# A two-sided feature network: joined VectorE instructions, fewer first transfers, later parameters

**Profiler page.** How to read it: one execution, slowest core, us unless ns; L and a number is a source line. 1 busy time by engine, 2 the same in 40 slices (tenths; PEclk the granted TensorE clock), 3 DMA queues, 4 the chain that set the end, 5 groups by cost and what they waited for, 6 DMA issues and landing times.

```text
span 119.6 us, 1372 instructions
## 1 busy us (share of the span) xinstructions
PE 113.3 (95%) x512; PEld 89.5 (75%) x512; DVE 104.1 (87%) x130; ACT 65.8 (55%) x65; POOL 8.9 (7%) x23
## 2 busy tenths in 40 slices
PE   6999999999899899989999999999999998999983
PEld 2588868886788588858888888888888886888740
DVE  0457589899999999999999999999999999992861
ACT  4556588769338905995279338905971795200000
POOL 7992000000000000000000000000000000000000
PEclk9999999999999999999999999999999999999999
DMA  3989999999996958787999786858680000000000
GB/s 90 295 294 330 394 421 426 420 404 414 418 346 202 317 152 307 205 289 189 298 379 279 211 260 188 318 156 322 192 296 5 0 0 0 0 0 0 5 0 1
DMA packets 7582, 26.39 MB, mean 221 GB/s; under 512 B 1280, under 2 KB 2056, under 8 KB 7576
## 3 DMA queue, kind: packets, MB, share of 16 engines
q1 hardware_dynamic: 7064, 26.22, 62.6%
q0 software_dynamic: 512, 0.09, 0.6%
HBM read 26.30 MB, written 0.00 MB: 220 GB/s over the span
## 4 chain that ended last, share of the span: by engine, by line
DVE 62%; PE 14%; DMA 13%; issue 5%; SPq 3%; ACT 1%; DVEq 0%
DVE low L247 30%; DMA raw<-packed 13%; DVE sums L258 12%; DVE sums_low L302 12%; PE acc L349 9%; DVE sums L264 7%; SPq L188 3%; DVE clipped L323 1%; PE acc L390 1%; PE p L392 1%; PE p L390 1%; PE p L391 1%; ACT high L220 1%; DVE clipped L326 0%; PE p L469 0%
## 5 line engine op out<-in xcount | busy, mean ns | idle before, releaser
L247 DVE TENSOR_TENSOR low<-raw,high 128x1280 fp32r<-128x1280 f32 (+3 forms) x49 | 55.1, 1164 | 7.6 <-ACT high L220 7.4
L220 ACT ACTIVATE high<-raw 128x1280 fp32r<-128x1280 f32 (+3 forms) x49 | 46.7, 1005 | 7.4 <-DMA raw<-packed 7.1
L349 PE MATMUL acc<-high 128*128 128x512 f32 (+1 forms) x106 | 33.8, 395 | 0.4 <-ACT high L220 0.2
L349 PE MATMUL acc<-high,low 128*128 128x512 f32 (+1 forms) x106 | 33.3, 390 | 0.0
L238 ACT ACTIVATE sums_high<-sums 128x1024 fp32r<-128x1024 f32 (+1 forms) x14 | 17.9, 1277 | 27.0 <-DVE sums L264 17.3
L349 PE MATMUL acc<-low,high 128*128 128x512 f32 (+1 forms) x106 | 32.1, 385 | 0.0
L349 PEld LDWEIGHTS acc<-high 128*128 128x128 f32 x106 | 20.3, 195 | 5.6 <-ACT high L220 1.2
L349 PEld LDWEIGHTS acc<-high,low 128*128 128x128 f32 x106 | 20.2, 193 | 4.0
L349 PEld LDWEIGHTS acc<-low,high 128*128 128x128 f32 x106 | 19.6, 188 | 4.0
L302 DVE TENSOR_TENSOR sums_low<-sums,sums_high 128x1024 fp32r<-128x1024 f32 (+1 forms) x14 | 20.2, 1483 | 0.0
L264 DVE TENSOR_TENSOR sums<-raw 128x1024 f32<-128x1024 f32 x7 | 8.5, 1218 | 0.4 <-DMA raw<-packed 0.4
(11 more groups left out here) (59 smaller groups left out, 74.3 us busy)
## 6 DMA issues: line engine op xcount, KB each, us to landing
raw<-packed SPq DMA_DIRECT2D x36, 640.0 KB, 5.5
raw<-packed SPq DMA_DIRECT2D x7, 256.0 KB, 4.8
raw<-packed SPq DMA_DIRECT2D x6, 128.0 KB, 3.0
w_sb<-w1t POOLq DMA_DIRECT2D x1, 64.0 KB, 3.3
w_diag<-w2t POOLq DMA_DIRECT2D x4, 4.0 KB, 4.7
w_diag<-w3t POOLq DMA_DIRECT2D x4, 0.1 KB, 5.0
b_col<-b POOLq DMA_DIRECT2D x4, 0.1 KB, 5.1
stm_sb<-side_to_move POOLq DMA_DIRECT2D x1, 2.0 KB, 3.1
```

What stands on the lines that cost most here:

```text
L220: nc.scalar.activation(high[:, s, cols], raw[:, s, cols], ACT.Copy).then_inc(high_ready, 1)
L247: nc.vector.tensor_tensor(low[:, s, cols], raw[:, s, cols], high[:, s, cols].bitcast(f32), ALU.subtract).then_inc(low_ready, 1)
L349: return nc.tensor.matmul(acc[side * HB + hb][:, cols], w[:, s, hb * P:(hb + 1) * P], x[:, s, start + cols.start:start + cols.stop], start ...
```

**Timings so far.**

| | before |
|---|---|
| median of 3 runs | 121.45 us (121.05 to 122.28) |
| the profiled execution's own time | 121.4 us |
| its span | 119.6 us |
| granted TensorE clock | 0.999 of full |
| TensorE (PE) busy | 113.3 us, 95% |
| VectorE (DVE) busy | 104.1 us, 87%, 130 instructions |
| ScalarE (ACT) busy | 65.8 us, 55% |
| chain that ended last, by engine | DVE 62%, PE 14%, DMA 13% |
| DMA | 26.39 MB, mean 221 GB/s |

**Reference program.**

```python
B, IN, H = 512, 5120, 256
wh = jnp.clip(white_features @ W_ft.T, 0.0, 1.0)   # (512, 5120) @ (5120, 256)
bh = jnp.clip(black_features @ W_ft.T, 0.0, 1.0)
x = jnp.concatenate([wh, bh], axis=1)
x = jax.nn.relu(x @ W1.T + b1)                     # W1 (32, 512)
x = jax.nn.relu(x @ W2.T + b2)                     # W2 (32, 32)
evaluation = x @ W3.T + b3                         # W3 (1, 32)
return evaluation * side_to_move[:, None]
```

**Patch.** Tile 1 arrives in two transfers and not three; tiles 2 and 3 arrive whole and not in three transfers each. ScalarE, VectorE and TensorE still take these tiles in the same pieces. GpSimd starts the 16 small loads of the parameters once `tile_used` is 16, and not at the start. From tile 8 on, VectorE makes the low parts of both tiles of a plain pair in one instruction of 2560 columns. In a seven-product pair the low parts of all sums are made in one instruction and not in two, and two of the sums (S3 and S1) in one; for that, S3 and S2 change their sign, and the end adds or subtracts accordingly.

```diff
+ARRIVALS = [PIECES[0], [slice(0, H + BATCH), BLACK]]
+COMES_IN = [[0, 1, 2, 3], [0, 0, 1]]
+PARAMS_AFTER = 2 * RING
...
-S1, S2, S3, S4 = (slice(4 * BATCH + i * P, 4 * BATCH + (i + 1) * P) for i in range(4))
+S3, S1, S2, S4 = (slice(4 * BATCH + i * P, 4 * BATCH + (i + 1) * P) for i in range(4))
-SUM_STEPS = 7
+SUM_STEPS = 6
...
-            for s in range(RING):
-                for i, cols in enumerate(PIECES[s]):
-                    arrival = piece_loaded[s][i] if s < FINE else raw_loaded[s]
-                    sync.dma_start(raw[:, s, cols], packed_v[:, s, cols]).then_inc(arrival, 16)
+            for s, arrivals in enumerate(ARRIVALS):
+                for i, cols in enumerate(arrivals):
+                    sync.dma_start(raw[:, s, cols], packed_v[:, s, cols]).then_inc(piece_loaded[s][i], 16)
+            for s in range(len(ARRIVALS), RING):
+                sync.dma_start(raw[:, s, :], packed_v[:, s, :]).then_inc(raw_loaded[s], 16)
...
             gpsimd.wait_ge(consts_set, 3)
+            gpsimd.wait_ge(tile_used, PARAMS_AFTER)
             for dst, src in param_loads:
                 gpsimd.dma_start(dst, src).then_inc(params_loaded, 16)
...
-                    act.wait_ge(piece_loaded[s][i] if s < FINE else raw_loaded[s], 16)
+                    act.wait_ge(piece_loaded[s][COMES_IN[s][i]] if s < len(ARRIVALS) else raw_loaded[s], 16)
...
-                step(S1, raw[:, u, W1], raw[:, v, W1], ALU.add)
-                step(S3, raw[:, u, W0], raw[:, u, W1], ALU.subtract)
+                s31 = sums[:, b, S3.start:S1.stop].rearrange("p (i n) -> p i n", i=2)
+                a11_a22 = raw_padded[:, u * ROW:u * ROW + 2 * (ROW + P)].rearrange("p (i n) -> p i n", i=2)[:, :, 0:P]
+                a21 = raw[:, u, W1].rearrange("p (i n) -> p i n", i=1).to_broadcast([P, 2, P])
+                nc.vector.tensor_tensor(s31, a11_a22, a21, ALU.add).then_inc(sum_made, 1)
...
-            for t in range(RING, KT):
-                seven = PAIRS[t // 2] == "S"
-                if seven and t % 2 == 0:
-                    make_sums(SEVENS.index(t // 2))
-                dve.wait_ge(high_ready, split_through(t))
-                split_low(t % RING, columns(t))
-                if seven and t % 2:
-                    k = SEVENS.index(t // 2)
+            for p in range(RING // 2, KT // 2):
+                u, v = 2 * p, 2 * p + 1
+                su = u % RING
+                if PAIRS[p] == "S":
+                    k = SEVENS.index(p)
                     b = k % SUM_BUFS
-                    for i, cols in enumerate(SUM_PARTS):
-
-                        dve.wait_ge(sums_high_ready, k * len(SUM_PARTS) + i + 1)
-                        nc.vector.tensor_tensor(sums_low[:, b, cols], sums[:, b, cols],
-                                                sums_high[:, b, cols].bitcast(f32),
-                                                ALU.subtract).then_inc(sums_low_ready, 1)
+                    make_sums(k)
+                    for t in (u, v):
+                        dve.wait_ge(high_ready, split_through(t))
+                        split_low(t % RING, columns(t))
+
+                    dve.wait_ge(sums_high_ready, (k + 1) * len(SUM_PARTS))
+                    nc.vector.tensor_tensor(sums_low[:, b, :], sums[:, b, :], sums_high[:, b, :].bitcast(f32),
+                                            ALU.subtract).then_inc(sums_low_ready, 1)
+                else:
+                    dve.wait_ge(high_ready, split_through(v))
+                    nc.vector.tensor_tensor(low[:, su:su + 2, :], raw[:, su:su + 2, :],
+                                            high[:, su:su + 2, :].bitcast(f32), ALU.subtract).then_inc(low_ready, 2)
...
-                pe.wait_ge(sums_low_ready, (k + 1) * len(SUM_PARTS))
+                pe.wait_ge(sums_low_ready, k + 1)
```

More of the change, by code:

```diff
@@ L111, in sem @@
             return ctx.enter_context(nc.semaphore(name))
-        raw = sb("raw", [P, RING, ROW])
+        raw_padded = sb("raw", [P, RING * ROW + H])
+        raw = raw_padded[:, 0:RING * ROW].rearrange("p (s n) -> p s n", s=RING)
         high = sb("high", [P, RING, ROW], f32r)
@@ L143, in feature_net_kernel @@
         l1_ps, l2_ps, l3_ps = p1, p5, p6
-        piece_loaded = [[sem(f"piece_loaded{t}_{i}") for i in range(len(PIECES[t]))] for t in range(FINE)]
+        piece_loaded = [[sem(f"piece_loaded{t}_{i}") for i in range(len(a))] for t, a in enumerate(ARRIVALS)]
         raw_loaded = [sem(f"raw_loaded{s}") for s in range(RING)]
@@ L174, in loaded @@
             turn, s = divmod(t, RING)
-            return (turn if s < FINE else turn + 1) * 16
+            return (turn if s < len(ARRIVALS) else turn + 1) * 16
         def quarter(q):
@@ L273, in make_sums @@
                 dve.wait_ge(sum_made, k * SUM_STEPS + 2)
-                step(S2, sums[:, b, S1], raw[:, u, W0], ALU.subtract)
+                step(S2, sums[:, b, S1], raw[:, u, W0], ALU.add)
+                dve.wait_ge(sum_made, k * SUM_STEPS + 3)
+                step(T4, raw[:, v, WHITE], sums[:, b, T2], ALU.subtract)
                 dve.wait_ge(sum_made, k * SUM_STEPS + 4)
-                step(T4, raw[:, v, WHITE], sums[:, b, T2], ALU.subtract)
-                dve.wait_ge(sum_made, k * SUM_STEPS + 5)
-                step(S4, raw[:, v, W0], sums[:, b, S2], ALU.subtract)
+                step(S4, raw[:, v, W0], sums[:, b, S2], ALU.add)
             nc.vector.memset(zeros[:, :], 0.0).then_inc(zeros_ready, 1)
@@ L307, in _ @@
             dve.wait_ge(sevens_done, 1)
             dve.wait_ge(p1_copied, 1)
-            nc.vector.tensor_tensor(u2[:, :], p6[:, :], shared[:, 0, :], ALU.add).then_inc(shared_made, 1)
+            nc.vector.tensor_tensor(u2[:, :], p6[:, :], shared[:, 0, :], ALU.subtract).then_inc(shared_made, 1)
             dve.wait_ge(shared_made, 1)
-            nc.vector.tensor_tensor(shared[:, 1, :], p7[:, :], u2[:, :], ALU.add).then_inc(shared_made, 1)
+            nc.vector.tensor_tensor(shared[:, 1, :], u2[:, :], p7[:, :], ALU.subtract).then_inc(shared_made, 1)
@@ L323, in _ @@
                     nc.vector.tensor_tensor(clipped[:, g, cols], acc[g][:, cols], shared[:, g, cols],
-                                            ALU.add).then_inc(added, 1)
+                                            ALU.subtract if g == 2 else ALU.add).then_inc(added, 1)
                     dve.wait_ge(added, g + i + 1)
```

**Predicted.** VectorE was taken as the bound until TensorE's some 3 us of waits were gone, then TensorE at 0.23 us a matmul. 1.6 + 1.2 = 2.8 us, less 0.3, gave 2.5 us: from 121.45 to 118.9 us, between 117.8 and 120.7.

**Outcome.** Run time went down by 1.4%.

| | before | after |
|---|---|---|
| median, runs on one chip | 121.28 us (121.05 to 122.28, 4 runs) | 119.66 us (119.29 to 120.04, 4 runs) |
| the profiled execution's own time | 121.4 us | 120.04 us |
| its span | 119.6 us | 118.2 us |
| granted TensorE clock | 0.999 | 0.996 |
| TensorE busy | 113.3 us | 112.5 us |

The ratio after / before is 0.9857, with a 95% interval from 0.9816 to 0.9899. On 121.28 us that is 1.7 us less (1.2 to 2.2).

What follows compares the result with a forecast made beforehand.

Steps and rivals of the forecast that it cites:

- 1.6 us for joining: VectorE's tile pairs: two instructions fewer in each of 7 seven-product pairs, one in each of 9 plain pairs, saving 1.6 us.
- 1.2 for the start: Before VectorE's first sums: three tiles of 0.66 MB at about 400 against 300 GB/s, without the parameters, counted as 1.2 us.
- 0.3 lost on TensorE: At tile 1: its weights now come with its white features, so both splits queue up, costing TensorE 0.3 us.
- a fixed part of 0.07 us an instruction: VectorE instructions: about 0.07 us each regardless of columns, estimated from (2.01 - 0.6 x 2.80) / 4.8.
- VectorE's gain counts only until TensorE stops waiting: From 21.99 to 99.29 us: VectorE's saving counts fully until TensorE's 3 us of waits go; then 0.23 us a matmul.
- Parameters in the middle: Parameter loads moved to mid-kernel: claimed to cost nothing, since the parameters are needed at about 103 us.
- The strongest way to a slower kernel: At the start TensorE idles over 2 us and joined pairs hold back the refill: 122.8 us; slower had chance 0.04.

**Why the prediction was right, and which term was off.**

The forecast was 118.9 us in a range from 117.8 to 120.7, with faster by over 1% as the likely outcome; measured were 119.66 us, ratio 0.9857 (0.9816 to 0.9899). The gain was forecast at 2.5 us and is 1.7 (1.2 to 2.2), so the way and the larger part were right and the size was too large. The forecast's sum was 1.6 us for joining and 1.2 for the start, less 0.3 lost on TensorE. The runs give 1.3 for joining and 0.45 for the start, and no loss.

**The main cause: joining removed 23 fixed parts of VectorE instructions, and that took away waits of TensorE.** TensorE's waits for the low parts of the sums fell from 2.1 to 1.0 us. With the joined instructions alone the ratio is 0.9895 (0.9866 to 0.9924), 1.3 of the 1.7 us. The forecast had worked out a fixed part of 0.07 us an instruction from two sums of durations. From its first sums to its last two plain pairs VectorE needs 77.21 us before and 75.76 us after, with 21 instructions less: 0.069 us each, as forecast. The Trainium skill, "VectorE: DVE Perf Modes", section on the TRN2 errata, gives (N + 151) / 0.96 GHz for one float32 tensor-tensor instruction. This trace agrees for the instruction by itself (2560 columns: 2824 ns by it, 2822 ns measured), but taken as a price per instruction its 151 cycles, 0.157 us, would make of 23 instructions an estimate of 3.6 us; in the traces instructions that follow one another overlap (two of 1280 columns take 1.484 us each and 2.88 us together), and one less is worth 0.069 us.

**That VectorE's gain counts only until TensorE stops waiting was right, and it already caps the change.** Before, TensorE waited for the low parts of the sums four times, the last time near 99 us; after, three times, the last at 51.7 us, and from there it runs on at 0.227 us a matmul. The third of these waits ends at 52.41 us before and 51.71 us after, 0.70 us earlier: 0.16 from the start, 0.55 from the 8 instructions that are gone up to there. The end of the matmuls is at 103.03 + 10.89 = 113.92 us before and 101.64 + 10.89 = 112.53 after, 1.39 us earlier, so the second half added 0.69 us, while VectorE had saved another 1.45 - 0.55 = 0.90 us in it. That the rest can't be had was shown by taking 2.4 us from VectorE on top of the change: at tiles 10 and 11 the span fell from 118.2 to 116.9 us, at tiles 20 and 21 only to 118.0 (medians 118.97 and 119.84 us). The forecast had put TensorE's waits, and so the most that VectorE could win, at some 3 us; down to 116.9 us the span has fallen by 2.7, and one wait of 0.4 us is left. So of the 1.6 us that were put down for joining, about 1.25 could arrive: 0.14 belongs to the last two plain pairs, which nobody waits for, and 0.2 ran into TensorE.

**The term that was off is the size of the start.** The forecast put 1.2 us there, from three tiles moved at 400 in place of 300 GB/s. In the profiled execution VectorE's first sums, which wait for tile 9, came 0.16 us earlier (21.83 in place of 21.99); the kernel with only the new arrivals had the ratio 1.0006 (0.9980 to 1.0031), with only the later parameters 0.9982 (0.9960 to 1.0003), with both 0.9963 (0.9942 to 0.9985), which is 0.45 us. First, the rate rose less than assumed: from 296 to 339 GB/s between 6 and 9 us and from 333 to 372 between 9 and 12 us, with the DMA engines busy all the time, and it reached 420 only after 12 us. That is (43 + 39) x 3 us = 0.25 MB more, 0.6 us at 420 GB/s. The mistake was to put the low rate down to the small transfers alone, when all that the rows said was that small transfers and a low rate fell together. In one profile each, the rate between 9 and 12 us was 336 GB/s with only the new arrivals and 351 with only the later parameters; in the four with both it was 372 to 410.

Second, not even the 0.6 us shows in tile 9's landing, 21.73 in place of 21.89 us in the profiled pair. More had moved by then, 340 GB/s x 21.73 us = 7.39 MB in place of 326 x 21.89 = 7.14 MB, but the ten tiles up to tile 9 are only 6.55 MB. The extra 0.25 MB went to other transfers, which can only be those of tiles behind tile 9. With both edits of the start and the old instructions tile 9's transfer was issued at nearly the same time (8.98 and 8.79 us) and landed at 21.12 us, when 339 x 21.12 = 7.16 MB had moved. So over the four profiled executions with this start the first sums came at 21.22 to 21.83 us. Why the transfers behind tile 9 got more of the rate in some executions was not tried and stays open.

**The loss of 0.3 us on TensorE at tile 1 did not occur as described, and was no loss.** Tile 1 came in time. Tile 2, whole, kept ScalarE waiting for 2.74 us, and TensorE started it at 11.69 us in place of 11.26, but TensorE then had less to wait for at the first seven-product pair: 0.38 us idle in place of 0.75. The idle moved forward; the end of that wait is VectorE's to set. The same kernel without the joined instructions agrees: it had no such long idle at tile 2 and waited 0.54 us at the first seven-product pair. Nor does such an idle need the new arrivals: with the joined instructions alone, and the transfers as before, TensorE stood idle for 1.08 us before 6.79 us.

**Parameters in the middle cost nothing, as said.** With only the later parameters VectorE's 1280-column instructions took 1481 ns on average, against 1484 before, and in the kernel after TensorE did not wait at 101.64 us, where it first needs the parameters to be there.

**The strongest way to a slower kernel, a start that stalls TensorE by over 2 us, did not come.** The stalls for high parts added up to 1.0 us and lay before VectorE's critical stretch.

**What to carry to other kernels.**

When two engines take turns as the bound, ask of each saved microsecond whether it lies before or after the last wait of the other: here 2.4 us off VectorE were worth 1.3 us when taken some 30 us into the kernel and 0.2 us at most some 54 us into it. Price a removed instruction by the start-to-start time of instructions that follow one another (0.07 us beyond the columns), not by what one alone has on top. And a slope in the DMA rate at the start is no measure of what larger transfers will give; count it only once a run shows it.

**What the hardware showed that was not expected.**

The DMA engines were busy for a share of 1.00 at 339 GB/s (6 to 9 us) and of 1.02 at 421 GB/s (12 to 22 us) in the same kernel: a full busy share did not say which rate they ran at. The same program up to the first sums had them at 21.22, 21.55, 21.76 and 21.83 us in four profiled executions, a spread of 0.6 us that is as large as the effect looked for; from about 15 us on, tiles land about 1.6 us apart in each of them, so what an execution has lost by then it still lacks at the first sums.
